# A graph network's scatters and gathers follow VectorE's counts instead of landings

## The chip, the cores and the metric

One core of a Trainium2 chip runs the whole program in one launch. The metric is device time in microseconds (us), the median of three runs. Engines are TensorE (PE in the rows, PEld for its weight loads), VectorE (DVE), ScalarE (ACT), GpSimd (POOL) and SyncE (SP); 16 DMA engines move data.

## The reference

3125 nodes with 128 features pass through four graph layers, each behind a layer norm and a relu and added back to x. The first three use the same 50,000 edges (src, dst); the fourth draws its own hypergraph.

```
edge_index = stack([src, dst])
h = relu(layernorm(x)); x = x + gat_4_heads(h, edge_index)        # exp(leaky(s_src[src]+s_dst[dst])) weights
h = relu(layernorm(x)); x = x + hyperbolic_midpoint(h, src, dst, edge_weight)
                         # num = segment_sum(w * gx[dst], src);  den = segment_sum(w * (gamma-1)[dst], src)
h = relu(layernorm(x)); x = x + two_layer_gat_8_heads(h, edge_index)
h = relu(layernorm(x)); x = x + three hypergraph convolutions with batch norms
```

So each of the first three layers needs, for every edge, one row of the node table, scaled and added to the sum of the edge's source node.

## The kernel before

Edges are held as ET = 391 tiles of 128. A sort gives each edge a slot in a DRAM `table` of 416 rows of 128 slots, in which a partition's successive slots belong to successive edges of its nodes. Later a layer gathers, for each of the 416 rows, one record per partition from DRAM with an indirect DMA of GpSimd, and VectorE adds it to the sums. All indirect DMAs are issued by GpSimd; each has 128 descriptors and adds 16 to a semaphore when it has landed.

A block is a piece of program that every engine must have finished before the next begins. The blocks that matter follow each other in this order.

- **Placing** (`place_edges`, 242 to 392 us). TensorE and VectorE compute the slots of 49 groups of eight tiles; VectorE counts each finished group in `placed`. GpSimd gathers 25 blocks of x in node order (L970) and then scatters the edge tiles 0 to 47 to the table (`put_records`, L917), eight tiles per finished group.
- **First layer norm** (`layer_norm_once` with `beside`, 397 to 525 us). VectorE computes; beside it GpSimd scatters tiles 48 to 101.
- **Scores** (`scores_once`, 529 to 1019 us). VectorE computes exact products and sums for four heads (`errors`: 20 steps a head, `sums`: 129 steps a head; each step adds one to the semaphore `v`). Beside it GpSimd scatters tiles 102 to 390 and waits for all of them.
- **Records and the first layer's gathers** (`store_records` L1505, `sum_neighbours` L1628). They are not touched: GpSimd gathers into a ring of 8 parts of 8 rows, and waits only until VectorE has added the part that it overwrites.
- **Second layer's gathers** (`blend_and_count`, 2171 to 2975 us). GpSimd gathers 416 rows of 129 floats (L1192) into 4 buffers of 26 rows. Beside this, in the same block, 490 tiles are counted into a matrix: VectorE makes a 128x800 selector (L1244), ScalarE the other factor (L1272, L1274), TensorE multiplies them (L247) through a ring of 8. VectorE's queue is fixed: for each of 100 column blocks it makes that block's selectors and then adds about four gathered rows (`add_row`, L1232). The early blocks have more tiles than the late ones.

In placing, norm, scores and the second layer every indirect DMA belongs to one of IN_FLIGHT = 4 lanes, and before each fourth one GpSimd waits until all earlier ones have landed (`wait_landed`). In the second layer VectorE waits with the first row of a buffer until all 26 rows have landed.

Of the kernel before, what the change touches and what calls it, by code (L numbers as in the profile page):

```python
# [4 lines left out]

# [7 lines left out]
ALU = mybir.AluOpType  # L13
# [19 lines left out]
class Ctx:  # L33
# [23 lines left out]

    def lanes(self, name):
        return [self.gather_sem(f"{name}{k}") for k in range(IN_FLIGHT)]

# [379 lines left out]
def scores_once(nc, K, h, w_col, a_col, s_col, d_col, table, listed):  # L440
# [7 lines left out]
    with ExitStack() as stack:  # L448
# [3 lines left out]
        HALF = NP // 2  # L452
        part = c.ps("part", (P, 4 * 512))[:, 0:HALF]
# [138 lines left out]
IN_FLIGHT = 4  # L592
PUT_EARLY, PUT_BEFORE = 48, 102
# [311 lines left out]
def wait_landed(eng, landed, count):  # L905

    for k in range(IN_FLIGHT):
        eng.wait_ge(landed[k], 16 * ((count - k + IN_FLIGHT - 1) // IN_FLIGHT))


def put_records(pool, K, table, first, end, listed):

    for t in range(first, end):
        lanes = min(P, E - t * P)
        if t % IN_FLIGHT == 0 and t:
            wait_landed(pool, listed, t)
        pool.indirect_dma_start(table, bass.IndirectOffsetOnAxis(ap=K["place"][0:lanes, t:t + 1], axis=0),  # L917
                                K["record"][0:lanes, t, :], None).then_inc(listed[t % IN_FLIGHT], 16)

# [16 lines left out]
def place_edges(nc, K, x_dram, table, listed):  # L936
# [3 lines left out]
    with ExitStack() as stack:  # L940
# [9 lines left out]
        placed, zeroed, gathered = c.sem("placed"), c.sem("zeroed"), c.lanes("gathered")  # L950
# [7 lines left out]
        @block.gpsimd  # L958
        def _(pool):
            pool.memset(earlier[:, :, :], 0.0).then_inc(begun, 1)  # L960
            pool.wait_ge(begun, 1)

            pool.affine_select(out=earlier[:, :, :], in_=earlier[:, :, :], compare_op=ALU.is_ge, fill=-1.0,
                               base=-1, pattern=[[0, 4], [1, P]], channel_multiplier=-1).then_inc(begun, 1)
            pool.memset(x[:, NB - 1, :], 0.0).then_inc(zeroed, 1)
            pool.wait_ge(zeroed, 1)
            for b in range(NB):
                if b % IN_FLIGHT == 0 and b:
                    wait_landed(pool, gathered, b)
                pool.indirect_dma_start(x[:, b, :], None, x_dram, bass.IndirectOffsetOnAxis(ap=K["order"][:, b:b + 1], axis=0),  # L970
                                        bounds_check=N - 1, oob_is_err=False).then_inc(gathered[b % IN_FLIGHT], 16)
# [166 lines left out]
def blend_and_count(nc, c, table, rec_dram, ct_dram, K, passed, sums, turn):  # L1138
# [3 lines left out]
    BUFS, ROWS = 4, 26  # L1142
    SETS = SLOT_ROWS // ROWS
# [12 lines left out]
    got = c.sb("got", [P, BUFS, ROWS, D + 1])  # L1156
# [3 lines left out]
    gathered, free = c.lanes("gathered"), [c.sem(f"free{k}") for k in range(BUFS)]  # L1160
# [18 lines left out]
    with nc.Block() as block:  # L1179
        @block.gpsimd  # L1180
        def _(pool):
            pool.iota(when_i[:, :], [[1, SLOT_ROWS]], base=0, channel_multiplier=0).then_inc(counting, 1)
            pool.wait_ge(ready, 1)
            for n in range(SETS):
                buf = n % BUFS
                if n >= BUFS:
                    pool.wait_ge(free[buf], n // BUFS)
                for r in range(ROWS):
                    t = n * ROWS + r
                    if t % IN_FLIGHT == 0 and t:  # L1190
                        wait_landed(pool, gathered, t)
                    pool.indirect_dma_start(got[:, buf, r, :], None, rec_dram,  # L1192
                                            bass.IndirectOffsetOnAxis(ap=slot[:, t:t + 1], axis=0)).then_inc(gathered[t % IN_FLIGHT], 16)

        @block.vector
        def _(dve):
# [23 lines left out]
            def add_row(t):  # L1220

                n, r = t // ROWS, t % ROWS
                buf = n % BUFS
# [8 lines left out]
                dve.scalar_tensor_tensor(out, got[:, buf, r, :], weight[:, t:t + 1], out, ALU.mult, ALU.add).then_inc(added, 1)  # L1232
# [621 lines left out]
def first_layer(nc, K, table, listed, rec_dram, w_dram, a_dram):  # L1854
# [3 lines left out]
    with ExitStack() as stack:  # L1858
# [3 lines left out]
        with ExitStack() as inner:  # L1862
# [4 lines left out]
            layer_norm_once(nc, K, h, "norm0", beside=lambda pool: put_records(pool, K, table, PUT_EARLY, PUT_BEFORE, listed))  # L1867
# [1149 lines left out]
def gnn_kernel(nc, x, src, dst, edge_weight, l0_w, l0_a, l2_w1, l2_a1, l2_w2, l2_a2, w1, b1, g1, be1, w2, b2, g2, be2, w3, b3, out):  # L3017
# [15 lines left out]
    with ExitStack() as stack:  # L3033
# [4 lines left out]
        with ExitStack() as inner:  # L3038
            listed = Ctx(nc, inner, "table").lanes("listed")
# [33 lines left out]
```

## Time and profile before

| | us |
|---|---|
| median of 3 runs (4740.78 to 4753.93) | 4753.15 |
| profiled execution, its own device time | 4735.69 |
| span of the profiled execution | 4733.9 |
| VectorE busy | 2853.0 (60%) |
| GpSimd busy | 1936.0 (41%) |
| TensorE busy | 1690.8 (36%) |
| ScalarE busy | 1639.7 (35%) |

The profile is of one execution. The shares of busy time are means over blocks that stand one behind the other, each with its own limit; what an edit is worth is read from the block that it is in. The mean granted clock of TensorE over the span is 0.632 of full speed.

### The profile page before, as it was taken

Reading aid. Unit: us, or ns where it says so; the run is one execution under the profiler, and the core shown is the slowest. Engines: PE = TensorE matmul, PEld = TensorE weight load, DVE = VectorE, ACT = ScalarE, POOL = GpSimd, SP = SyncE. Lnnn points to the kernel's source line nnn. Section 1 sums busy time; section 2 is a strip of 40 time slices with the busy share of each in tenths; the row PEclk is TensorE's granted clock in tenths of the full one; section 3 lists DMA queues with packets and bytes.
Section 4 is the critical chain, followed back from the end, with each engine's and each line's share of the span. In section 5 each row is a group of like instructions: output and inputs, shape, how many; then the busy total and the mean of one; then the engine's idle time right before and its main releaser. Section 6 shows DMA issues by size and latency. Waiting matters only on the chain. (4 is left out here: it accounts for less than half of the span.)

```text
span 4733.9 us, 47312 instructions
## 1 busy us (share of the span) xinstructions
PE 1690.8 (36%) x10711; PEld 949.7 (20%) x10711; DVE 2853.0 (60%) x4818; ACT 1639.7 (35%) x4317; POOL 1936.0 (41%) x1847
## 2 busy tenths in 40 slices
PE   3162111100000000004766333222223069899989
PEld 2041111100000000001221111111111059444444
DVE  5838399861777779894554333747777857422131
ACT  1331212100656567204666443124444455111010
POOL 0055555556777730005555554267777540000000
PEclk9586555555555555555565665655555579899999
DMA  3000000015666630001222222167877535778846
GB/s 129 14 19 1 3 1 1 1 39 161 167 183 185 184 79 0 0 5 37 54 67 75 63 62 58 58 194 239 266 234 244 157 116 150 272 243 276 271 164 205
DMA packets 215388, 553.44 MB, mean 117 GB/s; under 512 B 46178, under 2 KB 112412, under 8 KB 214405
## 3 DMA queue, kind: packets, MB, share of 16 engines
q0 software_dynamic: 99984, 272.83, 21.3%
q1 hardware_dynamic: 115188, 278.18, 17.3%
q8 instruction: 82, 1.34, 0.1%
q14 instruction: 134, 1.09, 0.1%
HBM read 485.70 MB, written 65.20 MB: 116 GB/s over the span
## 5 line engine op out<-in xcount | busy, mean ns | idle before, releaser
L2712 PE MATMUL fourth_bank<-fourth_tile,fourth_z 128*128 128x512 f16 (+1 forms) x2800 | 562.8, 363 | 19.9 <-DVEq L2873 10.1
L1192 POOL DMA_INDIRECT blend_got<-rec,blend_slot x416 | 401.6, 965 | 372.9 <-DMA blend_got<-rec,blend_slot 256.8
L2074 POOL DMA_INDIRECT heads_got<-rec,heads_slot x416 | 470.2, 1130 | 176.0 <-issue 124.0
L917 POOL DMA_INDIRECT table<-edges_record,edges_place x391 | 412.6, 1055 | 294.3 <-DMA table<-edges_record,edges_place 185.1
L1628 POOL DMA_INDIRECT sum_got<-rec,sum_slot x416 | 459.5, 1105 | 151.7 <-issue 125.1
L247 PE MATMUL blend_count<-blend_mov,blend_stat 128*128 x980 | 368.5, 475 | 327.3 <-DVE blend_mov L1244 212.0
L203 PE MATMUL edges_p_key<-kept_ident,edges_key_row 128*128 128x128 f32 x4 | 1.1, 428 | 1032.7 <-DVEq L170 1032.7
L1702 DVE TENSOR_TENSOR rounds_y<-rounds_y,sum_got 128x516 f32 x416 | 290.8, 699 | 121.5 <-issue 31.4
L1244 DVE TENSOR_SCALAR blend_mov<-built_iota_low,built_low 128x800 f16 x490 | 218.2, 446 | 195.7 <-PE blend_count L247 93.0
L2712 PEld LDWEIGHTS fourth_bank<-fourth_tile,fourth_z 128*128 128x128 f16 x2800 | 262.6, 99 | 314.1 <-issue 19.6
L2187 DVE TENSOR_TENSOR third_a_y<-third_a_y,heads_got 128x520 f32 x416 | 287.6, 691 | 51.7 <-issue 42.3
L2163 DVE TENSOR_TENSOR heads_got<-heads_got,heads_factor 128x390 f32<-128x390 f32 x416 | 232.0, 558 | 110.6 <-issue 102.0
L1719 ACT ACTIVATE sum_got<-sum_got,edges_place 128x129 f32<-128x129 f32 x672 | 198.7, 389 | 264.3 <-issue 207.5
L1232 DVE SCALAR_TENSOR_TENSOR second_sums<-blend_got,blend_weight,second_sums 128x129 f32 x416 | 124.4, 349 | 249.2 <-DMA blend_got<-rec,blend_slot 205.7
L1272 ACT ACTIVATE blend_gap<-built_iota_ten,built_offset 128x128 f32 x490 | 196.8, 402 | 149.3 <-issue 105.4
L2225 ACT ACTIVATE heads_got<-heads_got,heads_factor 128x65 f32<-128x65 f32 x832 | 217.2, 340 | 87.7 <-DVEq L2157 51.1
L247 PEld LDWEIGHTS blend_count<-blend_mov,blend_stat 128*128 x980 | 102.0, 104 | 598.1 <-issue 573.4
L203 PEld LDWEIGHTS edges_p_key<-kept_ident,edges_key_row 128*128 128x128 f32 x4 | 0.7, 218 | 1033.4 <-issue 1033.4
L1719 ACT ACTIVATE sum_got<-sum_got,sum_weights 128x129 f32<-128x129 f32 x576 | 169.4, 387 | 108.2 <-issue 90.6
L247 PE MATMUL heads_degrees<-heads_one,heads_flipped 128*128 128x1 f16 x625 | 44.4, 170 | 390.6 <-issue 172.5
L130 POOL MEMSET edges_src_i<- 128x128 int32 x1 | 0.2, 206 | 418.4 <-POOLq L1081 418.4
L1274 ACT ACTIVATE blend_stat<-blend_gap x490 | 151.5, 309 | 55.2 <-issue 1.7
(666 smaller groups left out, 4454.1 us busy)
## 6 DMA issues: line engine op xcount, KB each, us to landing
fourth_tile<-cs SPq DMA_DIRECT2D x100, 800.0 KB, 4.4
fourth_tile<-ct SPq DMA_DIRECT2D x100, 800.0 KB, 4.6
ct<-blend_cst SPq DMA_DIRECT2D x20, 1000.0 KB
heads_counts<-ct SPq DMA_DIRECT2D x25, 800.0 KB
cs<-heads_flipped SPq DMA_DIRECT2D x25, 800.0 KB
attend_cnt<-ct SPq DMA_DIRECT2D x50, 256.0 KB
sort_low_wide<-low SPq DMA_DIRECT2D x4, 3136.0 KB
attend_cnt<-ct SPq DMA_DIRECT2D x25, 288.0 KB
```

The costliest lines, as they stand in the source:

```text
L247: return pe.matmul(out, lhsT, rhs, start=False, stop=True, skip_group_check=True)
L917: pool.indirect_dma_start(table, bass.IndirectOffsetOnAxis(ap=K["place"][0:lanes, t:t + 1], axis=0), K["record"][0:lanes, t, :], None).the ...
L1192: pool.indirect_dma_start(got[:, buf, r, :], None, rec_dram, bass.IndirectOffsetOnAxis(ap=slot[:, t:t + 1], axis=0)).then_inc(gathered[t % ...
L1244: dve.tensor_scalar(at_slot(mov, at), K["iota_low"][:, :], K["low"][:, bass.ds(t, 1)], None, ALU.is_equal).then_inc(mov_ready, 1)
L1628: pool.indirect_dma_start(got[:, t % (HELD * PART), :], None, rec_dram, bass.IndirectOffsetOnAxis(ap=slot[:, t:t + 1], axis=0)).then_inc(g ...
L1702: dve.tensor_tensor(sums, sums, got[:, t % (HELD * PART), 0:heads * F1], ALU.add).then_inc(added, 1)
L1719: last = act.activation(part, part, ACT.Copy, scale=weights[half][:, k, r:r + 1])
L2074: pool.indirect_dma_start(got[:, buf, r, :], None, rec_dram, bass.IndirectOffsetOnAxis(ap=slot[:, t:t + 1], axis=0)).then_inc(gathered[buf ...
L2163: dve.tensor_tensor(part, part, factor[:, buf, r, ON_ACT:heads].unsqueeze(2).to_broadcast([P, heads - ON_ACT, F1]), ALU.mult).then_inc(sca ...
L2187: dve.tensor_tensor(out, out, got[:, buf, r, 0:WIDTH], ALU.add).then_inc(added, 1)
L2225: last = act.activation(part, part, ACT.Copy, scale=factor[:, buf, r, h:h + 1])
L2712: last = pe.matmul(bank[m][:, 0:w], z2[s % 2][:, k, part, :], tile[:, n % RING, at:at + w], start=(k == 0 and part == 0), stop=(k == NB - ...
```

## The change

The lanes and `wait_landed` are gone; each of the three users gets another rule for when GpSimd may issue.

- **Placing.** The 25 gathers and 48 scatters go out two at a time, each pair when VectorE has finished one more group of eight tiles. Their landings are waited for once, at the end of the gathers' block (the scatters' only in the scores).
- **First layer norm.** Nothing is scattered beside it any more. Tiles 48 to 101 move to the scores.
- **Scores.** Tiles 48 to 390 go out in groups of 4. Each group waits for a number of VectorE's steps in `v`; the numbers are spread over the block by a table of step lengths (3 for an error step, 1 for a sum step, 758 in all), shifted by PUT_AHEAD = 16 tiles. All landings are waited for once, at the end.
- **Second layer.** The four buffers of 26 rows become a ring of 12 parts of 4 rows, each part with a semaphore of its own. GpSimd waits, from part 12 on, only for VectorE's additions of the part that is overwritten (`added`); VectorE waits for the landing of 4 rows at a time, and the `free` semaphores are gone.

```diff
 scores_once:
-            put_records(pool, K, table, PUT_BEFORE, ET, listed)
-            wait_landed(pool, listed, ET)
+            lengths = [1] * 2 + [3] * ERROR_STEPS
+            for k in range(heads):
+                lengths += ([3] * ERROR_STEPS if k + 1 < heads else []) + [1] * SUM_STEPS
+            elapsed = list(accumulate(lengths))
+            for t in range(PUT_EARLY, ET, PUT_GROUP):
+                due = (t - PUT_EARLY - PUT_AHEAD) * elapsed[-1] // (ET - PUT_EARLY)
+                if due > 0:
+                    pool.wait_ge(v, sum(1 for at in elapsed if at <= due))
+                put_records(pool, K, table, t, min(t + PUT_GROUP, ET), listed)
+            pool.wait_ge(listed, 16 * ET)
 put_records:
-        if t % IN_FLIGHT == 0 and t:
-            wait_landed(pool, listed, t)
-        pool.indirect_dma_start(table, ...).then_inc(listed[t % IN_FLIGHT], 16)
+        pool.indirect_dma_start(table, ...).then_inc(listed, 16)
 place_edges:
             for b in range(NB):
-                if b % IN_FLIGHT == 0 and b:
-                    wait_landed(pool, gathered, b)
+                if b >= 2:
+                    pool.wait_ge(placed, b // 2)
                 pool.indirect_dma_start(x[:, b, :], ...)
             for g in range(PUT_EARLY // GROUP_E):
-                pool.wait_ge(placed, g + 1)
-                put_records(pool, K, table, g * GROUP_E, (g + 1) * GROUP_E, listed)
-            wait_landed(pool, gathered, NB)
+                for t in range(g * GROUP_E, (g + 1) * GROUP_E, 2):
+                    pool.wait_ge(placed, max(g + 1, (NB + t) // 2))
+                    put_records(pool, K, table, t, t + 2, listed)
+            pool.wait_ge(gathered, 16 * NB)
 blend_and_count:
-    BUFS, ROWS = 4, 26
+    PART, HELD = 4, 12
-    got = c.sb("got", [P, BUFS, ROWS, D + 1])
+    got = c.sb("got", [P, HELD * PART, D + 1])
-            for n in range(SETS):
-                buf = n % BUFS
-                if n >= BUFS:
-                    pool.wait_ge(free[buf], n // BUFS)
-                for r in range(ROWS):
-                    t = n * ROWS + r
-                    if t % IN_FLIGHT == 0 and t:
-                        wait_landed(pool, gathered, t)
-                    pool.indirect_dma_start(got[:, buf, r, :], ...).then_inc(gathered[t % IN_FLIGHT], 16)
+            for part in range(SLOT_ROWS // PART):
+                if part >= HELD:
+                    pool.wait_ge(added, (part - HELD + 1) * PART)
+                for t in range(part * PART, (part + 1) * PART):
+                    pool.indirect_dma_start(got[:, t % (HELD * PART), :], ...).then_inc(gathered[part % HELD], 16)
 add_row:
-                if r == 0:
-                    wait_landed(dve, gathered, (n + 1) * ROWS)
+                if t % PART == 0:
+                    dve.wait_ge(gathered[part % HELD], (part // HELD + 1) * 16 * PART)
-                if r == ROWS - 1:
-                    dve.wait_ge(added, t + 1)
-                    dve.sem_inc(free[buf], 1)
 first_layer:
-            layer_norm_once(nc, K, h, "norm0", beside=lambda pool: put_records(pool, K, table, PUT_EARLY, PUT_BEFORE, listed))
+            layer_norm_once(nc, K, h, "norm0")
```

## Rows read from the trace of the kernel before

**Rows 1.** Costliest groups of the page, GpSimd: busy, mean ns | idle before, releaser
```profile
L1192 POOL DMA_INDIRECT blend_got<-rec,blend_slot x416 | 401.6, 965 | 372.9 <-DMA blend_got<-rec,blend_slot 256.8
...
L917 POOL DMA_INDIRECT table<-edges_record,edges_place x391 | 412.6, 1055 | 294.3 <-DMA table<-edges_record,edges_place 185.1
L1628 POOL DMA_INDIRECT sum_got<-rec,sum_slot x416 | 459.5, 1105 | 151.7 <-issue 125.1
```

**Rows 2.** Stage of 804 us: PE, PEld, DVE, ACT, POOL busy, clock, DMA
```profile
2171.00:2975.00 804.00, 426.30 (x1290) 127.25 (x1290) 345.08 (x917) 416.42 (x1082) 402.05 (x417) 0.59 0.24 61
```

**Rows 3.** Timeline, end of the first norm: start, length, instruction, [idle before]
```profile
473.42 1.83 DVE L426 TENSOR_SCALAR scored_h<-scored_h 128x3200 f32<-128x3200 f32 x1
...
517.70 0.96 POOL L917 DMA_INDIRECT table<-edges_record,edges_place  x1 [1.94 <-DMA table<-edges_record,edges_place]
518.97 0.97 POOL L917 DMA_INDIRECT table<-edges_record,edges_place  x1 [0.30 <-issue]
524.66 0.40 SPq L1872 DMA_DIRECT2D scored_w_all<-in_L_gnn_W_dram  x1
```

**Rows 4.** Timeline inside the same layer norm, VectorE and GpSimd
```profile
434.64 3.49 DVE L305 TENSOR_TENSOR norm_big<-norm_big 128x3200 f32<-128x3200 f32 x1
435.03 3.95 POOL L917 DMA_INDIRECT table<-edges_record,edges_place  x1 [0.30 <-issue]
```

**Rows 5.** Timeline: end of the score block; a scatter without landing waits
```profile
1001.73 0.57 DVE L320 TENSOR_TENSOR once_s<-once_p,once_acc 128x400 f32<-128x400 f32 x1
...
1018.72 0.26 DVE L580 TENSOR_TENSOR scored_d_col<-once_acc 128x25 f32<-128x25 f32 x1
...
1020.01 0.92 POOL L917 DMA_INDIRECT table<-edges_record,edges_place  x1 [0.30 <-issue]
...
1028.37 13.70 DVE L1492 TENSOR_TENSOR records_rec<-scored_h,scored_w_all 128x3200 f32<-128x3200 f32 x4 [9.39 <-PEq L448]
...
1043.64 0.97 POOL L1505 DMA_INDIRECT rec<-records_rec,edges_order  x1 [0.30 <-issue]
```

**Rows 6.** Timeline, VectorE going from one block to the next without transfers
```profile
2037.26 3.49 DVE L1097 TENSOR_TENSOR ball_big<-second_h 128x3200 f32<-128x3200 f32 x1 [0.53 <-PEq L402]
```

**Rows 7.** Waits of VectorE and of GpSimd, 2181 to 2985 us (total, times, longest)
```profile
DVE second_sums L1232 <- DMA blend_got<-rec,blend_slot: 205.7, 12, 25.6
...
POOL blend_got L1192 <- DMA blend_got<-rec,blend_slot: 256.8, 101, 4.4
```

**Rows 8.** Timeline of VectorE: four of twelve additions that waited for landings
```profile
2229.61 1.14 DVE L1232 SCALAR_TENSOR_TENSOR second_sums<-blend_got,blend_weight,second_sums 128x129 f32 x4 [7.87 <-DMA blend_got<-rec,blend_slot]
...
2356.84 0.62 DVE L1232 SCALAR_TENSOR_TENSOR second_sums<-blend_got,blend_weight,second_sums 128x129 f32 x2 [0.52 <-DMA blend_got<-rec,blend_slot]
...
2518.67 0.62 DVE L1232 SCALAR_TENSOR_TENSOR second_sums<-blend_got,blend_weight,second_sums 128x129 f32 x2 [5.58 <-DMA blend_got<-rec,blend_slot]
...
2950.55 0.35 DVE L1232 SCALAR_TENSOR_TENSOR second_sums<-blend_got,blend_weight,second_sums 128x129 f32 x1 [24.94 <-DMA blend_got<-rec,blend_slot]
```

**Rows 9.** Timeline of VectorE: last additions and the next block's first operation
```profile
2965.91 1.41 DVE L1232 SCALAR_TENSOR_TENSOR second_sums<-blend_got,blend_weight,second_sums 128x129 f32 x5
2974.68 3.52 DVE L1355 TENSOR_TENSOR second_sums<-second_sums 128x3225 f32<-128x3225 f32 x1 [7.36 <-PEq L81]
```

**Rows 10.** Busy time, second part of the second layer's gathers
```profile
2535.00:2967.00 432.00, 174.64 (x572) 54.16 (x572) 158.33 (x440) 179.96 (x453) 214.77 (x224) 0.60 0.25 63
```

**Rows 11.** Busy time in the placing block, with and without scatters beside it
```profile
330.00:345.00 15.00, 9.71 (x153) 7.05 (x150) 5.25 (x12) 4.56 (x8) 8.72 (x9) 0.89 0.02 2
380.00:392.00 12.00, 10.44 (x225) 8.38 (x221) 9.03 (x21) 7.17 (x12) 0.00 (x0) 1.00 0.01 3
```

**Rows 12.** Timeline of TensorE in the placing block
```profile
338.76 0.17 PE L247 MATMUL place_p_found<-sort_before,sort_low_wide 128*128 128x25 f16 x1 [1.10 <-issue]
```

**Rows 13.** Waits of GpSimd in the first layer's gathers, 1100 to 1760 us
```profile
POOL sum_got L1628 <- issue: 125.1, 402, 2.3
POOL sum_got L1628 <- DVE rounds_y L1702: 18.4, 13, 8.8
```

More of the change, by code:

```diff
@@ L4 @@
 from contextlib import ExitStack
+from itertools import accumulate
 import concourse.bass as bass
@@ L56, in gather_sem @@
         return self.by_gather[-1]
-    def lanes(self, name):
-        return [self.gather_sem(f"{name}{k}") for k in range(IN_FLIGHT)]
     def sem(self, name):
@@ L452, in scores_once @@
         HALF = NP // 2
+        ERROR_STEPS, SUM_STEPS = 20, 1 + 8 * (D // LANES - 1) + 8
+        PUT_GROUP, PUT_AHEAD = 4, 16
         part = c.ps("part", (P, 4 * 512))[:, 0:HALF]
@@ L949, in place_edges @@
         begun, v, equal, masked, found, taken = (c.sem(n) for n in ("begun", "v", "equal", "masked", "found", "taken"))
-        placed, zeroed, gathered = c.sem("placed"), c.sem("zeroed"), c.lanes("gathered")
+        placed, zeroed, gathered = (c.sem(n) for n in ("placed", "zeroed", "gathered"))
         x = K["x"]
@@ L1159, in blend_and_count @@
     loaded, v, turned, sought, ready, counting = (c.sem(n) for n in ("loaded", "v", "turned", "sought", "ready", "counting"))
-    gathered, free = c.lanes("gathered"), [c.sem(f"free{k}") for k in range(BUFS)]
+    gathered = [c.gather_sem(f"gathered{k}") for k in range(HELD)]
     mov_ready, gap_ready, stat_ready, slot_free = c.sem("mov_ready"), c.sem("gap_ready"), c.sem("stat_ready"), c.sem("slot_free")
@@ L1183, in _ @@
             pool.wait_ge(ready, 1)
-            for n in range(SETS):
-                buf = n % BUFS
-                if n >= BUFS:
-                    pool.wait_ge(free[buf], n // BUFS)
-                for r in range(ROWS):
-                    t = n * ROWS + r
-                    if t % IN_FLIGHT == 0 and t:
-                        wait_landed(pool, gathered, t)
-                    pool.indirect_dma_start(got[:, buf, r, :], None, rec_dram,
-                                            bass.IndirectOffsetOnAxis(ap=slot[:, t:t + 1], axis=0)).then_inc(gathered[t % IN_FLIGHT], 16)
+            for part in range(SLOT_ROWS // PART):
+                if part >= HELD:
+                    pool.wait_ge(added, (part - HELD + 1) * PART)
+                for t in range(part * PART, (part + 1) * PART):
+                    pool.indirect_dma_start(got[:, t % (HELD * PART), :], None, rec_dram,
+                                            bass.IndirectOffsetOnAxis(ap=slot[:, t:t + 1], axis=0)).then_inc(gathered[part % HELD], 16)
         @block.vector
@@ L1220, in add_row @@
             def add_row(t):
-                n, r = t // ROWS, t % ROWS
-                buf = n % BUFS
-                if r == 0:
-                    wait_landed(dve, gathered, (n + 1) * ROWS)
+                part = t // PART
+                if t % PART == 0:
+                    dve.wait_ge(gathered[part % HELD], (part // HELD + 1) * 16 * PART)
                 if t % BATCH == 0:
@@ L1231, in add_row @@
                     dve.wait_ge(added, t - 1)
-                dve.scalar_tensor_tensor(out, got[:, buf, r, :], weight[:, t:t + 1], out, ALU.mult, ALU.add).then_inc(added, 1)
-                if r == ROWS - 1:
-                    dve.wait_ge(added, t + 1)
-                    dve.sem_inc(free[buf], 1)
+                dve.scalar_tensor_tensor(out, got[:, t % (HELD * PART), :], weight[:, t:t + 1], out, ALU.mult, ALU.add).then_inc(added, 1)
             for b in range(BLOCKS):
```

13 lines of the change are left out of this document (4 added, 9 removed).

## Prediction

> **What bounds the kernel now.** I read the page's costliest groups first. Two of GpSimd's three transfer groups sit idle until a DMA lands: 256.8 us before the second layer's gathers, 185.1 us before the scatters. The third, the first layer's gathers, which have no landing waits, has none of it [rows 1]. Idle GpSimd costs nothing by itself, so the next question is which block ends with it. Blocks stand one behind the other: a microsecond that a block ends earlier is a microsecond of the kernel, as long as no other engine ends it.
>
> In the first norm VectorE's last operation ends at 473.42 + 1.83 = 475.25 us, and GpSimd goes on scattering until 519.94, with a 1.94 us landing wait for every four. The next block's first instruction, SyncE's load, comes at 524.66 [rows 3]. So this block is ended by scatters. In the scores VectorE ends at 1018.98 us and GpSimd's last scatter at 1020.93; the next block starts at 1028.37 [rows 5]. Nearly a tie, with a tail behind it. In the second layer's gathers no engine is busy for even 55% of the 804 us [rows 2], while VectorE waits 205.7 us in 12 waits for gathered rows [rows 7]. VectorE also feeds TensorE there, so the block goes at the pace of the gathers.
>
> **First norm.** Removed: 54 scatters. Without them the block ends with VectorE at 475.25. From one block to the next without transfers VectorE needed 0.53 us [rows 6]; I allow 1. SyncE then starts at about 476.3 instead of 524.66: **gain 48 us**. VectorE's own operations there do not get shorter, since they already ran at full length beside slow scatters [rows 4]. The low bound is 519.94 - 475.25 = 44.7, if all the tail stays.
>
> **Scores.** Added: those 54 scatters, so 343 instead of 289. One costs GpSimd 0.97 + 0.30 us without landing waits [rows 5], so 343 x 1.27 = 436 us, in a block of 490 us. The 86 waits on VectorE's steps are meant to be later than GpSimd: four scatters are 5.1 us, the step between two waits is 4 x 758 / 343 = 8.8 sum steps of 0.57 + 0.04 us [rows 5], so 5.4 us. The last wait ends at due = 324 x 758 / 343 = 716 of 758, some 42 x 0.61 = 26 us before VectorE's end; four scatters and a landing later GpSimd is done, 18 us ahead of VectorE. The block ends with VectorE at about 1019 again, and only the tail of 9.4 us [rows 5] shrinks. It was 5 to 9 us behind a block that GpSimd ended and 0.5 behind one that VectorE ended; some of it can be code or set-up of the next block: **gain 6 us**, bounds 0 and 8.8.
>
> Here the Trainium skill speaks against the change ("SBUF — State Buffer", section "SBUF: two separate sides"): a two-port VectorE operation, or one with two SBUF inputs against a reading GpSimd, locks GpSimd out for its whole length. The norm agrees: beside a 3.49 us operation with SBUF inputs a scatter took 3.95 us [rows 4]. For the scores the rule would have each scatter wait out one VectorE operation, which is rival E below. The 289 scatters already there went beside the same operations, and the one beside the last additions took 0.92 us [rows 5]; the whole group's mean is 1.055 us even with the norm's slow ones [rows 1]. I charge nothing.
>
> **Second layer's gathers.** VectorE's queue is fixed, so I take its old times and subtract the waits. Each wait was at a multiple of 26 rows. Row 156 was added at 2518.67 us, after waits of 7.87 + 0.52 + 5.58 = 13.97 [rows 8]: without them at 2504.7. Row 390 came at 2950.55, and the last addition ended at 2967.3 [rows 8, 9]; without all 205.7 us the end would be 2761.6. That is VectorE's bound.
>
> GpSimd's bound: 0.965 + 0.30 us a row [rows 1, 5]. Until row 156 VectorE takes a row every (2518.67 - 2356.84) / 104 = 1.56 us [rows 8], slower than GpSimd, so the ring of 48 is full and GpSimd has issued up to about row 200 at 2504.7. The other 216 rows take 216 x 1.265 = 273 us, so the last is issued at 2778; 2 us of landing and the last four additions give an end at 2782. VectorE wants a row every (2761.6 - 2504.7) / 260 = 0.99 us there and eats the lead of the ring up about 40 rows before the end. So the later bound is GpSimd's: 2967.3 - 2782 = 185.
>
> TensorE is the cover to check. In the second part it was busy 174.6 us [rows 10] and this now has to fit into about 2535 - 14 to 2782, so 260 us; with gaps of some 0.2 us for each of 194 selectors it needs 215. It fits, but tiles are unevenly spread, and after each of the long waits VectorE found the ring of 8 empty and could run ahead; that goes. I take off 5: **gain 180 us**. From below: if gathers beside the denser work cost 1.105 + 0.30 us like the first layer's [rows 1], 216 x 0.14 = 30 us more, so 150. From above: VectorE's 205.7. Clearing 12 instead of 8 semaphores and resetting them after the block: 1 us.
>
> What a stall becomes: GpSimd's 256.8 us of landing waits turn into waits for `added` in the first half and into nothing in the second. The first layer's ring of the same kind shows only 18.4 us for VectorE, the rest is issue [rows 13].
>
> **Placing.** 73 transfers as before, and the same order. This block is ended by VectorE and TensorE, but GpSimd slows them: beside it VectorE did 12 operations, four groups, in 15 us, so 3.75 us a group; after it 21, seven groups, in 12 us, so 1.71 [rows 11]. TensorE stops for about 1.1 us where no wait stands [rows 12]. No row says whether a transfer or a landing wait holds it. If transfers do, nothing changes: 0. If pauses do and they vanish, GpSimd's own 73 x 1.3 = 95 us from 246 on ends at 343, and the block about 45 us earlier. If each of the now 48 or so waits brings a stop of 1.1 us where 25 did, it is 25 us longer. Nearest are the transfers, whose number stays: **0**, range -25 to +45.
>
> **Sum.** 48 + 6 + 180 - 1 + 0 = 233 us. On the profiled execution's own time 4735.69 - 233 = 4503. The median of the runs shown is 17 us above that execution, so I predict 4503 + 17 = **4520 us**.
>
> **Rivals.** (A) The second layer turns into TensorE's and VectorE's block: the catch-up after each wait was real and costs 3 us for each of ten waits, and the gathers slow to 1.4 us. Gain there 120 to 150: 4550 to 4580. For it: TensorE needs 215 of 260 us. Against: its busy time was won at the low clock for most of it (0.60 [rows 10]). Chance 0.2. (B) The stops in placing go with the pauses: another 20 to 45 us, 4475 to 4500. For it: the stop comes once for four transfers. Against: nothing releases it that I can see. Chance 0.17. (C) The change doesn't do what it says: the additions' counts release GpSimd as late as landings did, so only the norm is won, 4753 - 54 = 4699. Against: after row 156 VectorE waited in all ten buffers, so it is ahead. Chance 0.03. (D) Slower: every indirect transfer that is no longer followed by a pause holds the other engines on their path. There are 73 + 343 + 416 = 832; at 233 / 832 = 0.28 us each the gain is gone, at 0.35 us the kernel takes about 4811. For it: placing, (3.75 - 1.71) us a group at two transfers a group is 1.0 us each. Against: in the scores VectorE's operations keep 0.57 us beside scatters [rows 5]. Chance 0.04. (E) GpSimd is held back by VectorE's operations in the scores: each scatter waits out one of 0.57 us [rows 5], 343 x (1.27 + 0.57) = 631 us, and the block ends 631 - 490 = 141 us late: 4520 + 141 = 4661. This is where the rule of the Trainium skill quoted above leads. For it: the 3.95 us scatter [rows 4]; against: 0.92 us beside the last additions. Chance 0.03. My forecast, within 20 us: the remaining 0.53.
>
> The range goes from B to A, **4470 to 4580**, and leaves out C, D, E and the outer ends of A and B, together under 2 in 10. A change under 0.3% (14 us) cannot be told from none here. Faster 0.95, same 0.01, slower 0.04.
>
> **What would show it.** The norm's next block should start near 476; the scores should take 490 us with GpSimd's last scatter some 20 us before VectorE's end, with scatters of about 1 us. In the second layer: VectorE's waits for gathers near nothing until some 40 rows before the end, then short ones; GpSimd at 1.25 to 1.3 us a row in the second half; a block of about 620 instead of 804 us. Placing should keep 150 us. I am wrong if placing moves by more than 20 us, if scatters in the scores take over 1.4 us, or if VectorE's waits for TensorE in the second layer grow by more than 20 us.

## The result, and the profile after

The changed kernel takes 4772.96 us (median of 10 runs, 4758.24 to 4786.41), the kernel before on the same chip 4746.81 (10 runs). The ratio is 1.0058, interval 1.004 to 1.0076: 0.6% slower, where I had predicted 4520 us, with a range of 4470 to 4580.

Most single steps came as forecast. The first norm's block ends with VectorE at 483.27 us and SyncE follows 0.48 us later; from the norm's first operation to the next block it is 49 us shorter than in [rows 3]. Timeline of the changed kernel:

```profile
481.44 1.83 DVE L424 TENSOR_SCALAR scored_h<-scored_h 128x3200 f32<-128x3200 f32 x1
483.75 0.40 SPq L1865 DMA_DIRECT2D scored_w_all<-in_L_gnn_W_dram  x1
```

Beside the scores a scatter takes 0.97 us (median of 343; the longest 1.31), the last comes 17 us before VectorE's end, and the tail of [rows 5] is gone: the next block's first operation starts 0.53 us after VectorE's last one. But the block runs from 488.39 to 1034.81 us, 546 instead of 490:

```profile
1017.38 0.91 POOL L917 DMA_INDIRECT table<-edges_record,edges_place  x1 [0.30 <-issue]
...
1034.61 0.20 DVE L589 TENSOR_TENSOR scored_d_col<-once_acc 128x25 f32<-128x25 f32 x1
...
1035.34 3.49 DVE L1485 TENSOR_TENSOR records_rec<-scored_h,scored_w_all 128x3200 f32<-128x3200 f32 x1 [0.53 <-PEq L446]
```

VectorE's waits there say where the 56 us are: 38.2 + 26.3 + 19.6 = 84.1 us for ScalarE and TensorE, against 13.1 + 1.7 + 12.9 = 27.7 ahead of the same three operations in the kernel before. First the change, then the kernel before (total, times, longest):

```profile
DVE once_part L560 <- ACT once_hh L515: 38.2, 2, 30.4
DVE once_e_rows L567 <- PE once_bank L491: 26.3, 3, 13.6
DVE once_acc L579 <- ACT once_p L509: 19.6, 1, 19.6
```

```profile
DVE once_part L551 <- ACT once_hh L506: 13.1, 2, 8.4
DVE once_acc L570 <- ACT once_p L500: 12.9, 1, 12.9
DVE once_e_rows L558 <- PE once_bank L482: 1.7, 1, 1.7
```

The timeline of the changed scores shows the cause at work (GpSimd scatters every 1.27 us throughout, most of its rows left out):

```profile
524.71 1.12 PE L491 MATMUL once_bank<-kept_ident,once_p_rows 128*128 128x128 f32 x4 [1.36 <-issue]
525.98 0.97 POOL L917 DMA_INDIRECT table<-edges_record,edges_place  x1 [0.30 <-issue]
...
532.13 1.88 DVE L572 SCALAR_TENSOR_TENSOR once_e_rows<-once_part,once_ah,once_e_rows 128x1600 f32<-128x1600 f32 x1
...
535.59 0.58 ACT L509 COPY once_p<-once_bank 128x512 f32<-128x512 f32 x1 [10.94 <-DMA lists_w_row<-in_edge_weight_dram]
...
536.23 1.12 PE L491 MATMUL once_bank<-kept_ident,once_p_rows 128*128 128x128 f32 x4 [10.40 <-issue]
```

Four transposes begin at 524.71 and should last a microsecond. ScalarE's copy of their bank starts at 535.59. The DMA named as its releaser is from another stage; what it waited for is TensorE. VectorE meanwhile runs at full speed.

In the second layer's stage the landing waits are gone and nothing is won: 810.6 us from the first gather (2195.93) to ScalarE's last copy, against 786.4 before. (Below, the length of this stage runs to ScalarE's last copy or to VectorE's last addition, whichever is later.) Each wait has been replaced. Page groups and waits of the change, 2195 to 3007 us:

```profile
L1189 POOL DMA_INDIRECT blend_got<-rec,blend_slot x416 | 402.0, 966 | 375.6 <-DVE second_sums L1228 258.2
```

```profile
DVE blend_mov L1237 <- issue: 215.8, 212, 5.9
DVE blend_mov L1237 <- PE blend_count L245: 165.9, 190, 5.6
DVE second_sums L1228 <- issue: 57.9, 55, 2.9
...
PE blend_count L245 <- issue: 252.6, 296, 7.9
...
PE blend_count L245 <- DVE blend_mov L1237: 30.6, 49, 5.5
```

GpSimd idled 256.8 us for landings [rows 7]; now it idles 258.2 us for VectorE's additions. VectorE waited 205.7 us for landings; that row is gone, but its waits ahead of the selectors (`blend_mov`) went from 93.0 for TensorE and 92.0 for nothing shown to 165.9 and 215.8, and ahead of the additions from 26.8 to 57.9. TensorE waited 212.0 us for VectorE's selectors before and waits 30.6 now, but its idle time with nothing named as the releaser went from 79.2 to 252.6 us. From row 200 on GpSimd issued a gather every 1.65 us, where I had expected 1.25 to 1.3. Placing (first gather to VectorE's last) takes 153.0 instead of 146.4 us.

The kernel before in its stage, 2170 to 3000 us:

```profile
DVE blend_mov L1244 <- PE blend_count L247: 93.0, 147, 4.8
DVE blend_mov L1244 <- issue: 92.0, 222, 6.7
DVE second_sums L1232 <- issue: 26.8, 42, 1.7
...
PE blend_count L247 <- DVE blend_mov L1244: 212.0, 70, 25.6
PE blend_count L247 <- issue: 79.2, 240, 1.6
```

### The profile page after: what moved, and what is told of

The parts are those of the page before. It is cut to its first block and busy times, and to the rows that moved or that the text cites. A ratio compares the mean times of both kernels' runs of the same rounds, so it can differ in the third digit from the quotient of the medians.

```text
span 4773.1 us, 46860 instructions
## 1 busy us (share of the span) xinstructions
PE 1734.6 (36%) x10711; PEld 962.0 (20%) x10711; DVE 2853.2 (60%) x4818; ACT 1641.8 (34%) x4317; POOL 1906.6 (40%) x1847
## 5 line engine op out<-in xcount | busy, mean ns | idle before, releaser
L1189 POOL DMA_INDIRECT blend_got<-rec,blend_slot x416 | 402.0, 966 | 375.6 <-DVE second_sums L1228 258.2
L917 POOL DMA_INDIRECT table<-edges_record,edges_place x391 | 388.1, 993 | 311.9 <-issue 110.0
L245 PE MATMUL blend_count<-blend_mov,blend_stat 128*128 x980 | 383.9, 485 | 323.7 <-issue 239.9
L1237 DVE TENSOR_SCALAR blend_mov<-built_iota_low,built_low 128x800 f16 x490 | 216.4, 442 | 390.1 <-issue 215.8
L1228 DVE SCALAR_TENSOR_TENSOR second_sums<-blend_got,blend_weight,second_sums 128x129 f32 x416 | 124.5, 350 | 75.3 <-issue 57.9
```

The costliest lines, as they stand in the source:

```text
L245: return pe.matmul(out, lhsT, rhs, start=False, stop=True, skip_group_check=True)
L1189: pool.indirect_dma_start(got[:, t % (HELD * PART), :], None, rec_dram, bass.IndirectOffsetOnAxis(ap=slot[:, t:t + 1], axis=0)).then_inc(g ...
L1237: dve.tensor_scalar(at_slot(mov, at), K["iota_low"][:, :], K["low"][:, bass.ds(t, 1)], None, ALU.is_equal).then_inc(mov_ready, 1)
```

## Experiments

The theories, numbered as in the texts below, which use no 3: (1) TensorE is held up while GpSimd issues indirect transfers without a pause, and the landing waits were that pause. (2) The transfers in flight do it. (4) VectorE and GpSimd lock each other out. (5) The number of GpSimd's events, whatever they are, does it. Each ratio is against the kernel before in the same round of runs. Lengths of stages come from one traced execution and are set against the first trace of before; where another round matters, it is said.

**The three parts alone**, each put into the kernel before.

> Only the second layer's gathers are changed (ring of 12 parts of 4 rows, no wait for landings); the first layer is that of before. By the prediction's sum 180 us faster than before. Theory 1 (the pauses let TensorE's results through, so that its work takes the time the landing waits gave back): within 0.5% of before, between 0 and 25 us slower, with VectorE's waits for landings gone and waits for TensorE and issue gaps of the same size in their place.

> Only the scatters of the first norm and of the scores are changed (none beside the norm, all of them beside the scores, paced by VectorE's steps, no waits for landings). By the prediction's sum 54 us faster (norm 48, scores 6). Theory 1: norm 48 us shorter and scores 50 to 56 us longer, so the whole within 15 us of before.

> Only the placing stage is changed (gathers and the first 48 scatters follow the counts of placed tiles in pairs, no waits for landings). By the prediction 0. Theory 1: 5 to 10 us slower, for its scatters and gathers now stand in the middle of TensorE's work. The three parts together should add up to the whole change's +26 us.

Measured: second layer alone 1.0074 (1.0048 to 1.0101), so 35 us slower; norm and scores 0.9997 (0.9984 to 1.0011); placing 1.0017 (1.0002 to 1.0031). The last two fit theory 1, the first is 10 us worse than its bound. Its stage took 819.8 us. The sum of the three is 0.9% with an interval of some 0.3 to either side, which cannot be told from the whole change's 0.6%. Most of the loss is in the second layer, and norm and scores cancel: norm 49 us shorter and the tail 9, scores 541 instead of 490. Placing took 154.3 us, against 144.6 and 146.3 in the other two kernels of this round, whose placing is that of before.

**A ring by itself.** The first probe's work on three engines; a round is one turn of this ring:

```python
for r in range(ROUNDS):                      # TensorE
    if r: pe.wait_ge(back, r)
    for q in range(4): last = pe.transpose(bank[q], from[q], ident)
    last.then_inc(turned, 1)
# ScalarE: wait turned, copy bank -> mid;  VectorE: wait copied, copy mid -> from
# GpSimd: 64 x indirect_dma_start(got[:, t, :], ...), with or without a wait each 4
```

> A kernel of its own, not the reference's computation: ten blocks in turn, each with the same ring of 30 rounds on three engines (four 128x128 transposes on TensorE, a 128x512 copy by ScalarE out of PSUM, a 128x512 copy by VectorE, and back to TensorE), while GpSimd does in turn: nothing; 64 indirect gathers back to back; the same with a wait for the landings after every 4; the same with a small memset after every 4; after each one; 64 scatters of 8-byte records back to back; the same with a wait for the landings after every 4; only small memsets; nothing while SyncE issues 64 plain loads; and the back-to-back gathers again. Theory 1 (TensorE's completions are held back while GpSimd issues indirect transfers without a pause): a round of the ring beside back-to-back gathers or scatters takes 3 us or more over one beside nothing, the delay is in the step from TensorE to ScalarE, and with a pause after every 4 the ring goes on once for each pause. Theory 2 (the transfers in flight, not the issuing, do it): the memset pauses help nothing, only the waits for landings do, and plain loads slow the ring too. Theory 4 (VectorE and GpSimd share a port): the delay is in VectorE's step, and memsets alone show it as well. If none of them holds, the rounds differ by less than 0.3 us.

Measured, 30 us out of seven of its blocks: beside nothing, gathers back to back, gathers with landing waits each 4, gathers with a small memset each 4, scatters back to back, memsets alone, SyncE's plain loads (PE, PEld, DVE, ACT, POOL busy, clock, DMA share, GB/s):

```profile
20.00:50.00 30.00, 15.20 (x56) 9.88 (x56) 5.56 (x13) 7.62 (x13) 0.00 (x0) 1.00 0.00 0
120.00:150.00 30.00, 2.23 (x8) 1.43 (x8) 0.93 (x2) 1.17 (x2) 22.68 (x25) 1.00 0.18 52
225.00:255.00 30.00, 14.50 (x52) 9.30 (x52) 5.86 (x13) 8.03 (x14) 17.51 (x19) 1.00 0.15 42
350.00:380.00 30.00, 2.23 (x8) 1.43 (x8) 1.05 (x2) 1.17 (x2) 23.44 (x31) 1.00 0.18 52
585.00:615.00 30.00, 3.34 (x12) 2.14 (x12) 1.28 (x3) 1.76 (x3) 22.98 (x24) 1.00 0.02 1
800.00:830.00 30.00, 15.12 (x55) 9.93 (x56) 5.58 (x14) 7.62 (x13) 14.17 (x109) 1.00 0.00 0
865.00:895.00 30.00, 14.50 (x52) 9.29 (x52) 5.77 (x14) 8.09 (x14) 0.00 (x0) 1.00 0.33 92
```

TensorE does 56 transposes in 30 us alone and 8 beside back-to-back gathers: rounds of 11.2 instead of 2.25 us. The small memsets went into the 0.30 us that lie between two gathers anyway and made no pause (with memsets after each one a round still took 11.2 us once, then 5 to 7). Beside scatters the rounds came to 11.2 us too. The bytes fall out (a plain load stream of 92 GB/s holds nothing), and so does a port shared by VectorE and GpSimd (4): the memsets alone leave the pace, and VectorE's step is not the one that grows. Where the delay sits:

```profile
129.60 0.44 DVE L109 COPY kept_from<-kept_mid 128x512 f32<-128x512 f32 x1 [10.78 <-issue]
...
130.09 1.11 PE L96 MATMUL kept_bank<-kept_ident,kept_from 128*128 128x128 f32 x4 [10.10 <-issue]
...
140.18 0.59 ACT L103 COPY kept_mid<-kept_bank 128x512 f32<-128x512 f32 x1 [10.61 <-remote]
```

VectorE to TensorE is prompt (130.04 to 130.09), TensorE to ScalarE takes 9 us. Two things were new to me. The rounds grew only after some 17 gathers. And after the last gather's issue at 158.2 us the transfers were over at 160, yet ScalarE's next two copies came only at 163.28 and 167.48, and TensorE had idled 10.78 and 3.09 us (1.14 is normal) ahead of the rounds that followed them. So what holds outlasts the transfers.

**Which pause helps, and how long a run is harmless.**

> A kernel of its own, not the reference's computation, again ten blocks of one ring (40 rounds, 2.25 us each beside nothing) with 64 indirect gathers by GpSimd: a wait for all landings after every 8; after every 16; a wait for the landing of the gathers before the last 8 (which holds nothing up, but keeps few in flight); after every 4 a rest of two memsets of 128x1024 (some 1.9 us) with no wait for a landing; the same rest after every 16; a rest of one such memset after every 4; gathers of 32 rows instead of 128 back to back; and then back-to-back gathers beside a ring of TensorE and VectorE alone, of ScalarE and VectorE alone, and beside TensorE going through the same transposes with no waits. In the first probe the rounds grew only after some 17 gathers back to back, to 11.2 us, though every transfer had landed 2 us after its issue. Theory 1, made exact (a backlog behind GpSimd's issuing that only a pause of GpSimd works off): the rests after every 4 keep the rounds under 2.6 us as the landing waits did, the lagged wait helps nothing (11 us), rests or landing waits after every 16 leave rounds above 2.5 us or nearly none; the ring of ScalarE and VectorE alone keeps its pace, TensorE and VectorE alone are held up like the ring of three, and TensorE without waits goes at its own pace. Theory 2 (what is in flight): the lagged wait helps as much as the full one, and the rests do not.

Measured, blocks in the order of that text (the last four: 32 rows, TensorE with VectorE, ScalarE with VectorE, TensorE free):

```profile
60.00:90.00 30.00, 14.78 (x54) 9.58 (x55) 5.99 (x13) 7.62 (x13) 19.89 (x21) 1.00 0.16 44
160.00:190.00 30.00, 11.44 (x43) 7.17 (x41) 5.02 (x10) 5.86 (x10) 21.31 (x23) 1.00 0.17 48
270.00:300.00 30.00, 2.23 (x8) 1.43 (x8) 1.55 (x3) 1.76 (x3) 22.68 (x25) 1.00 0.19 52
400.00:430.00 30.00, 13.91 (x51) 8.71 (x49) 6.91 (x13) 7.62 (x13) 24.97 (x27) 1.00 0.13 38
545.00:575.00 30.00, 7.81 (x28) 5.01 (x28) 2.99 (x7) 4.08 (x7) 23.51 (x26) 1.00 0.18 48
640.00:670.00 30.00, 11.44 (x44) 7.44 (x42) 11.46 (x10) 5.86 (x10) 24.07 (x26) 1.00 0.15 44
750.00:780.00 30.00, 2.41 (x9) 1.43 (x8) 0.85 (x2) 1.17 (x2) 22.24 (x26) 1.00 0.06 14
900.00:930.00 30.00, 2.23 (x8) 1.43 (x8) 2.08 (x3) 0.00 (x0) 22.68 (x25) 1.00 0.19 52
1000.00:1030.00 30.00, 0.00 (x0) 0.00 (x0) 13.60 (x25) 14.81 (x24) 22.70 (x24) 1.00 0.19 53
1120.00:1150.00 30.00, 4.09 (x11) 1.91 (x11) 0.00 (x0) 0.00 (x0) 22.68 (x25) 0.50 0.19 53
```

Landing waits after 8 keep TensorE at full pace (54 transposes), after 16 they don't (43). Rests of two memsets after every 4, with no wait for a landing, help as well (51); the same after every 16 (28) and a single memset after every 4 (44) help only in part. The lagged wait helps nothing (8). It is a weak test of theory 2, because with or without it only one or two gathers are in flight at a time: each was over within 2 us, and one is issued every 1.25 us. And each pause that helps is also long enough for the transfers to land. Against theory 2 stand the hold that outlasts the last transfer and the plain loads that hold nothing. A quarter of the rows in each gather holds as much (9), so it is not their size. ScalarE with VectorE keeps its pace (24 rounds). TensorE without any waits of its own, which I had expected to keep its pace too, does 11 transposes in 30 us, one every 2.80 us. One weight load or matmul goes every 1.40 us; so TensorE itself is held, not its messages. The granted clock fell to 0.50 in this stretch; the step of 1.40 us is the same as in the rounds of 11.2 us (eight such steps), which ran at 1.00:

```profile
1121.31 0.37 PE L101 MATMUL kept_bank<-kept_ident,kept_from 128*128 128x128 f32 x1 [2.43 <-issue]
...
1122.70 0.18 PEld L101 LDWEIGHTS kept_bank<-kept_ident,kept_from 128*128 128x128 f32 x1 [2.62 <-issue]
...
1124.11 0.37 PE L101 MATMUL kept_bank<-kept_ident,kept_from 128*128 128x128 f32 x1 [2.43 <-issue]
```

**Pauses in the second layer's ring.** The ring of the change, with this in front of the gathers of a part (n = 1, 2, 4 parts):

```diff
+                if part and part % n == 0:
+                    for back in range(part - n, part):
+                        pool.wait_ge(gathered[back % HELD], (back // HELD + 1) * 16 * PART)
```

> The second layer's ring of 12 parts of 4 rows as in the change, but with a wait for the landings after every 4 gathers again; the first layer is that of before. Theory 1: the ring costs nothing by itself, the time is that of before within 0.3%, and VectorE's waits for landings stay gone or small. If the ring or its semaphores were the cost, it is as slow as the ring without waits, +0.7%.

> The same ring with a wait for the landings after every 8 gathers. The gathers then take (8 x 1.26 + 2.2)/8 = 1.54 us each instead of 1.84, 640 us instead of 764: up to 120 us faster than before if 8 back to back build no backlog that holds TensorE (the rounds of the first probe grew after 17). By the simplest form of theory 1 (any run longer than 4 costs TensorE what it gives the gathers): no gain.

> The same ring with a wait for the landings after every 16 gathers: 1.40 us each, 582 us. By theory 1 with a backlog that grows from gather to gather it is already felt: less gain than with 8, or none. By the prediction's own sum: near 180 us faster.

Measured, with no waits first: 1.0074; after 16: 1.002 (1.0003 to 1.0037); after 8: 0.9916 (0.9887 to 0.9945); after 4: 0.9941 (0.9924 to 0.9958). Stages: 819.8, 798.8, 754.1, 759.7 us. The ring by itself is a gain of 0.6%, which I had not expected; it is the missing waits that lose. After 8 the gathers took 721 us where I had said 640: GpSimd waited 151.3 us for VectorE's additions. By their intervals 8 and 4 cannot be told apart.

> A kernel of its own, not the reference's computation: one ring of TensorE, ScalarE and VectorE again, in turn: beside 64 back-to-back gathers with one transpose on TensorE in each round; with two; with two bf16 matmuls of 512 columns instead; then, with four transposes, beside 1,200 semaphore increments by GpSimd and nothing else; beside 600 memsets of 8 columns with no waits; beside 64 plain loads issued by GpSimd; beside gathers with a wait for landings after every 12; with a rest of one 128x1024 memset after every 2; and the same after each one. In the second probe TensorE, with no waits of its own, went through one transpose in 2.80 us at the worst, and four to a round gave 11.2 us. Theory 1, per instruction: one transpose to a round gives rounds of 2.8 us, two 5.6 us, two matmuls of 512 columns 5.6 us as well. If the hold is per round or per semaphore, all give 9 to 11 us. Theory 5 (not the chip's indirect transfers but the number of events that GpSimd leaves in the record holds TensorE's): increments or small memsets alone stretch the rounds. Otherwise these three rows stay at 2.25 us. After every 12: rounds of 2.5 to 4 us at the end of each run of 12. A rest after every 2 or each one: no hold.

Measured: one, two and two wide bf16 matmuls to a round gave rounds of 2.80 (at the end of the gathers), 5.60 and 5.60 us: a price for each TensorE instruction, whatever its size. Beside 1,200 increments and beside plain loads by GpSimd there were 56 transposes in 30 us, as alone, and beside the first probe's 192 memsets 55: theory 5 is out. The 600 memsets of this probe say nothing about TensorE, for the ring stood still while they ran, from 431.28 to 451.98 us. VectorE's copy, 0.43 us elsewhere, lasted as long as they did:

```profile
433.06 19.20 DVE L123 COPY kept_from<-kept_mid 128x512 f32<-128x512 f32 x1 [8.90 <-ACT kept_mid L112]
```

Here VectorE and GpSimd do exclude each other, as theory 4 has it, but this is not what holds TensorE beside the gathers. Gathers with a landing wait after every 12 left 51 transposes, and rounds of up to 2.5 us, better than I had said. A rest of 0.94 us after each gather left rounds of 2.25 us; after each second one they were 3.44 us, with VectorE's copy at 1.61 instead of 0.43 us beside the memset. With one transpose to a round the hold began only after 60 us and some 49 gathers, so the 17 gathers of the first probe are no property of the gathers.

**Rests without landings in the kernel.**

```diff
+                if part:
+                    for k in range(2):
+                        pool.memset(rest[:, :], 0.0).then_inc(rested, 1)
+                        pool.wait_ge(rested, 2 * part - 1 + k)
```

> The second layer's ring of 12 parts of 4 rows with no waits for landings, but with two memsets of 128x1024 by GpSimd after every 4 gathers, each waited for, some 1.9 us of rest; the first layer is that of before. Theory 1 (TensorE needs GpSimd to pause; that the landing is waited for is without meaning): the time of the ring with a wait for landings after every 4, 0.6% faster than before, and 1.3% faster than the ring without rests, although this kernel only adds work to it. Theory 2 (what is in flight): as slow as the ring without waits, or slower by its 196 us of memsets.

Measured: 0.9905 (0.9881 to 0.9929), stage 744.9 us. A kernel that only adds 206 waited-for memsets to the one that lost 0.7% wins 0.95%. TensorE's unexplained gaps are down to 60.7 us, below the 79.2 of before, and VectorE waits for gathers again:

```profile
PE blend_count L247 <- issue: 60.7, 216, 5.1
...
DVE second_sums L1231 <- DMA blend_got<-rec,blend_slot: 150.9, 39, 7.2
```

**Pauses where they are needed.** In the second layer n = 1 up to part 50, then 2. In the first layer:

```diff
-PUT_EARLY, PUT_BEFORE = 48, 102
+PUT_EARLY, PUT_BEFORE = 48, 76
-            put_records(pool, K, table, PUT_BEFORE, ET, listed)
+            put_records(pool, K, table, PUT_BEFORE, ET, listed, pause=8)
-            layer_norm_once(..., beside=lambda pool: put_records(pool, K, table, PUT_EARLY, PUT_BEFORE, listed))
+            layer_norm_once(..., beside=lambda pool: put_records(pool, K, table, PUT_EARLY, PUT_BEFORE, listed, pause=0))
```

> The second layer's ring with a wait for the landings after every 4 rows for the first 200 rows, where TensorE has most to do, and after every 8 for the other 216, where VectorE waits for gathers; the first layer is that of before. Theory 1: up to row 200 as with 4 (364 us of the stage), from there the 216 rows at the 1.6 us that the ring with 8 took for each: 345 us and a tail of 25, some 735 us against the 785 of before: 1.0% faster. If it only averages the two, 0.7%.

> Only the scatters of the first norm and of the scores are changed: beside the norm 28 instead of 54, without waits for landings (TensorE does nothing there), beside the scores the other 315, with a wait after every 8 instead of every 4; placing and the second layer are those of before. Theory 1: norm 45 us shorter, scores as long as before (315 scatters at 1.48 us are 466 us of its 490, and 8 back to back hold TensorE little): 1.0% faster, at least 0.6%. If pauses are worth nothing, the same, for the norm's 45 us are the norm's; if every scatter costs the scores what it did in the change, 0 to 10 us faster.

Measured: 0.98 (0.978 to 0.9821), stage 707.3 us, better than the expected 735; and 0.9879 (0.9852 to 0.9906), norm 49 us shorter although 28 scatters ran beside it, scores 497.3 us, and the tail gone. In both traces the third layer, which neither edit touches, is some 33 us shorter than in the trace of before (1042 and 1044 us instead of 1076). That is not a part of the gain: in this round the kernel before took 4711.4 us, not 4746.8, and no trace of it was kept. The edited stages account for 79 of the first kernel's 94 us and for 50 of the second one's 57.

**The change itself with its pauses back, and a version of both gains.**

> The whole change as it is, with pauses put back and nothing else altered: a wait for the landings after every 4 gathers or scatters in placing, after every 8 scatters beside the scores, and in the second layer after every 4 gathers up to row 200 and every 8 from there. Theory 1: the norm 48 us shorter as in the change, the scores 510 us (343 scatters at 1.48 us bound them; 546 in the change, 490 before), the second layer's stage 710 us (811 in the change, 786 before), placing as before: 48 - 20 + 76 = 104 us faster than before, 2.2%, and 130 us faster than the change, which has fewer waits. If the change's loss lay in its pacing by VectorE's counts or in its ring and not in the missing pauses, this kernel would stay within 0.5% of before.

> The kernel before with the two edits that gained alone, and neither the change's placing nor its pacing: 28 scatters without waits beside the norm and the rest with a wait after every 8 beside the scores; in the second layer the ring of 12 parts of 4 rows with a wait after every 4 gathers up to row 200 and every 8 from there. Alone they gave 1.2% and 2.0%. Theory 1: they lie in different stages and add up to 3.2%, 150 us faster than before; if either was helped by something common to both (the granted clock later in the kernel), less.

Measured: 0.9807 (0.9786 to 0.9829) and 0.9783 (0.9764 to 0.9802). The change with waits put back is 1.9% faster than before where without them it is 0.6% slower: pacing, ring and single semaphores are sound, and the pauses are the whole difference between the two. Placing took 145.6 us (153.0 in the change), the second layer's stage 725.0 and VectorE's scores 497.3. There the 343 scatters with their pauses become the end of the block: GpSimd's last one ends at 997.95, and the next block's first operation stands 20.8 us behind VectorE's end. For placing and scores only landing waits were put back; that a rest without landings does as well is measured in the second layer alone. The version of both gains is 2.2% faster than before and not 3.2, and by the intervals it cannot be told from the change with its waits. Its stage took 725.0 us, as in the other kernel of this round, instead of the 707.3 of the round before, and the third layer 1091 us in the execution profiled. The untouched third layer lay between 1042 and 1091 us in thirteen kernels. It issues gathers without waits beside TensorE, and I suspect that the hold costs time there too; I have not tried it.

## Why the prediction was wrong

**Right:** the first norm (49 us against 48), the length of a scatter (0.97 us), GpSimd's end 17 us ahead of VectorE's in the scores, the tail, no landing waits left in the second layer, and rival E's failure: VectorE's operations and the scatters kept their lengths beside each other in the scores. The rule that it weighed ("SBUF — State Buffer", section "SBUF: two separate sides" of the Trainium skill) speaks of VectorE and GpSimd; what decided is between GpSimd and TensorE.

**Wrong, the step that failed:** "Scores ... The block ends with VectorE at about 1019 again", and "I take its old times and subtract the waits". Both took the landing wait for a cost to GpSimd alone. It was also the rest in which TensorE caught up. The scores took 546 us; in the second layer not 180 us were won but 24 lost. "TensorE is the cover to check ... It fits" counted its busy time and gaps of 0.2 us for each selector. With GpSimd unpaused TensorE's unexplained gaps in that stage came to 252.6 us instead of 79.2; in the probes a pair of weight load and matmul cost 2.8 us. Of my three signs of being wrong one came true: VectorE's waits for TensorE in the second layer grew by 73 us (93.0 to 165.9), and I had allowed 20.

**Placing, predicted 0:** 6.5 us longer, 7.9 alone, and back at 145.6 with the landing waits put back. "No row says whether a transfer or a landing wait holds it": the landing waits don't, since the stage is shorter with them. That TensorE's stops in [rows 12] are the same hold at its start is my guess; no run shows it.

**The rival that came true is D**, which I gave 0.04: its break-even was 0.28 us a transfer, the outcome (26 us slower) is 259 / 832 = 0.31. What spoke against it was that VectorE kept its 0.57 us beside scatters. That was true and about the wrong engine. D's price for each transfer is only a mean, though: the transfers cost the scores 56 us, and beside the norm, where TensorE does nothing, 28 of them cost 0.4 us (78.8 us with them, 78.4 without).

**The row I missed** stood in the trace of before. The third layer's gathers have no landing waits, so what an unpaused stream does to TensorE could be read there. Kernel before, 3239 to 3245 us, TensorE and GpSimd:

```profile
3239.05 0.94 POOL L2074 DMA_INDIRECT heads_got<-rec,heads_slot  x1 [0.30 <-issue]
...
3241.25 0.16 PE L247 MATMUL heads_degrees<-heads_one,heads_counts 128*128 128x1 f16 x1 [1.12 <-issue]
3241.78 1.25 POOL L2074 DMA_INDIRECT heads_got<-rec,heads_slot  x1 [0.31 <-issue]
...
3242.68 0.27 PE L2111 MATMUL heads_p_own<-heads_ident,heads_counts 128*128 128x128 f16 x1 [1.26 <-issue]
...
3243.42 0.16 PE L247 MATMUL heads_degrees<-heads_one,heads_counts 128*128 128x1 f16 x1 [0.47 <-issue]
...
3244.21 0.21 PE L247 MATMUL heads_degrees<-heads_one,heads_counts 128*128 128x1 f16 x1
...
3244.28 0.27 PE L2111 MATMUL heads_p_own<-heads_ident,heads_counts 128*128 128x128 f16 x1
```

While GpSimd issues, single matmuls follow each other at 0.7 to 1.4 us, with nothing named as the releaser; GpSimd stops at 3243.0 for its ring, and from 3244.2 they follow at 0.07 us. I had read GpSimd's row of a stage like this for its lack of waits [rows 1, 13], and never TensorE's beside it.

## What to carry to other kernels

A landing wait on GpSimd's queue may be the only rest that a busy TensorE gets from software-issued transfers. Before taking it out, find a stretch of the trace in which GpSimd issues without pauses and read TensorE's rows there for gaps with no releaser. (All of this was measured in executions with a recorded timeline; see the last section.) Take the pauses out where TensorE has nothing to do, and make them rarer, not none, where it has: here every 8 transfers, and every 4 where TensorE has most to do.

## What was new about the hardware

- Beside indirect transfers issued back to back, TensorE in the probes passed one instruction (weight load or matmul) every 1.40 us, whatever its size, and this went on for 5 to 9 us after the last issue (158.2 to 163.28 and 167.48). ScalarE and VectorE went on. In the third layer of the kernel before most steps between held instructions were about 0.7 us, as at the start of the hold in the second probe; why half, no run shows.
- What starts it fits a count of TensorE's instructions since GpSimd last paused, better than time or gathers: 90 with TensorE free (7 us, 6 gathers), 60 to 70 with two to a round (28 to 36 us), some 80 with four (22 to 25 us), 76 with one (60 us, some 49 gathers). Sixteen gathers beside the ring of three are some 65 such instructions, twelve 48; one was held, the other not. That is an estimate over the probes' rounds, not a mechanism shown: what fills up stays open.
- A rest of 1.9 us after 4 gathers and a landing wait after 4 do equally well: 51 and 52 transposes in 30 us, against 56 alone and 8 without.
- Every time here comes from an execution with a recorded timeline, so these runs cannot say whether TensorE would be held in one without. The records of landings thin out in the held stretches: of the first probe's 64 gathers, which add 16 each, 206 of 1,024 were kept when they went out back to back and 971 with a landing wait after every 4. That may be a sign of it. The Trainium skill ("NOTIFIC — the notification-queue block", section "7.1 Overflow: three behaviours, one of which stalls the engine") says that the path which carries such records holds its producer back rather than losing one inside. No run here shows whether that is the cause.
- VectorE's copy of 0.43 us took 1.61 us when GpSimd's 128x1024 memset stood beside it, and 19.20 us beside 600 memsets of 128x8 issued without waits.
